# Attention scores read from the rotated operands in place, with one set of four PSUM banks

**Profile.** The page is one execution under the profiler, slowest core; times in us unless marked ns, Lnnn a source line. Parts: engine busy times, 40 slices in busy tenths (PEclk is TensorE's granted clock), DMA queues, the critical chain, the costliest instruction groups (busy, mean ns, idle before and its releaser), DMA issues. The chain is left out here.

```text
span 81.4 us, 1726 instructions
## 1 busy us (share of the span) xinstructions
PE 70.0 (86%) x638; PEld 54.3 (67%) x638; DVE 55.0 (68%) x140; ACT 40.4 (50%) x70; POOL 29.8 (37%) x67
## 2 busy tenths in 40 slices
PE   3989999999898999984999999959994998949920
PEld 1337788887588999964889886738873464236700
DVE  0360039479756999587889469944699879969370
ACT  4599201658448036452224598172053639989200
POOL 6000424442750198997002780202325320217400
PEclk9999999999999999999999999999999999999999
DMA  0999999997000299286900000000000000000034
GB/s 18 219 325 373 409 376 378 383 432 316 8 8 0 54 229 263 59 180 165 233 26 0 0 8 0 0 0 8 0 0 0 0 12 0 0 0 0 0 133 165
DMA packets 5592, 9.72 MB, mean 119 GB/s; under 512 B 592, under 2 KB 4304, under 8 KB 5328
## 3 DMA queue, kind: packets, MB, share of 16 engines
q1 hardware_dynamic: 5440, 9.55, 36.5%
q10 hardware_dynamic: 144, 0.06, 0.3%
HBM read 6.58 MB, written 0.61 MB: 88 GB/s over the span
## 5 line engine op out<-in xcount | busy, mean ns | idle before, releaser
L954 PE MATMUL ps<-wtok,xraw 128*128 128x256 f32 (+1 forms) x60 | 16.8, 437 | 0.6 <-DMA xraw<-patches 0.5
L954 PEld LDWEIGHTS ps<-wtok,xraw 128*128 128x128 f32 (+1 forms) x60 | 12.5, 215 | 4.4 <-DMA wtok<-w_tok 2.1
L365 POOL TENSOR_TENSOR rstd<-veps,minus_half 128x1 f32<-128x1 f32 (+2 forms) x9 | 5.6, 622 | 11.3 <-DVE veps L648 6.9
L640 DVE SCALAR_TENSOR_TENSOR h<-small,ps 128x256 f32<-128x256 f32 (+1 forms) x5 | 2.4, 480 | 7.8 <-PE ps L954 7.8
L500 ACT ACTIVATE xn<-h,shift,rstd 128x256 f32<-128x256 f32 (+1 forms) x5 | 3.0, 600 | 7.9 <-POOL shift L377 7.9
L729 DVE TENSOR_TENSOR rot<-act_qk,trig 128x592 f32<-128x592 f32 x8 | 5.8, 763 | 1.6 <-ACT act_qk L519 1.6
L612 ACT ACTIVATE rotT<-ps,deq 128x592 f32<-128x592 f32 x8 | 6.0, 854 | 1.6 <-DVE hmx L887 1.6
L939 PE MATMUL ps<-filler 128*128 128x512 bf16 x18 | 5.6, 449 | 1.3 <-POOL filler L348 1.3
L744 DVE TENSOR_TENSOR em<-ps,mask 74x592 f32<-74x592 f32 x8 | 5.9, 764 | 0.8 <-PE ps L1003 0.8
L365 POOL TENSOR_TENSOR rrms<-rms,minus_half 128x1 f32<-128x1 f32 (+1 forms) x4 | 2.4, 588 | 11.2 <-DVE rms L759 11.2
L397 POOL TENSOR_SCALAR w1s<-w1s,winv 128x256 f32<-128x256 f32 x8 | 5.9, 749 | 0.4 <-DVE winv L705 0.4
(11 more groups left out here) (122 smaller groups left out, 149.5 us busy)
## 6 DMA issues: line engine op xcount, KB each, us to landing
rotT<-rot SPq DMA_DIRECT2D x8, 296.0 KB, 4.1
xraw<-patches SPq DMA_DIRECT2D x3, 384.0 KB, 6.1
wq<-w_qkvu SPq DMA_DIRECT2D x2, 512.0 KB, 7.5
w1s<-w SPq DMA_DIRECT2D x1, 1024.0 KB, 10.5
w2s<-w SPq DMA_DIRECT2D x1, 1024.0 KB, 12.6
out<-y SPq DMA_DIRECT2D x4, 148.0 KB, 1.9
wtok<-w_tok SPq DMA_DIRECT2D x1, 384.0 KB, 4.5
wtok<-w_tok SPq DMA_DIRECT2D x1, 256.0 KB, 3.8
```

The source lines that it names most:

```text
L365: return nc.gpsimd.tensor_tensor(dst, src, minus_half[0:n, 0:dst.shape[1]], ALU.pow)
L954: last = nc.tensor.matmul(ps[0:n, acc_bank("tok", i), 0:D], x_tile(i)[:, k, :], wtok[:, k, :], start=k == 0, stop=k == KF - 1)
```

**Old kernel.**

| what | time, us |
|---|---|
| median of three executions | 83.67 |
| the profiled execution | 83.41 |
| its span in the profile | 81.4 |
| TensorE busy | 70.0 (86%) |
| VectorE busy | 55.0 (68%) |
| ScalarE busy | 40.4 (50%) |
| score products, 128 records | 5.8 |
| mask passes, 8 | 5.9 (764 ns each) |
| the eight transfers into `rotT`, 296 KB each, median from issue to landing | 4.1 |

**Computes.**

```python
q, k = silu(q), silu(k)                       # (16, 8 heads, 37, 32)
q = concat([q * cos(th), q * sin(th)], -1)    # th = theta * position; now 64 per head
k = concat([k * cos(th), k * sin(th)], -1)
mask = exp(slope_rate * tril)
energy = einsum("bhne,bhme->bhnm", q, k) * mask
out = einsum("bhnm,bhmd->bhnd", energy, v)
out = out * rsqrt(mean(out ** 2) + 1e-6)      # over the 256 channels
out = (u * out) @ out_w.T + out_b
```

**Modification.**

`rotT` and its eight transfers go. Each head's score is now the sum of two products of 32 rows, one of the cosine part and one of the sine part, read from `rot` where they lie; the four heads of a channel tile sit in four row groups and write to four banks, and the two channel tiles to different columns of a bank. The constant `HG` is `H // KD`, four. All four score banks are used by every pair, so a pair waits until the one before it has been masked. The mask and `em` are laid out to fit, the hidden tile `hT` lies over `rot`, and the orders of the lists of TensorE, ScalarE and VectorE change.

```diff
-        mask = sb("mask", [P, 2, NA, PN])
+        mask = sb("mask", [P, HG, KD, PN])
-        rotT = sb("rotT", [P, 2, NA, T])
-        em = sb("em", [P, 2, 2, NA, PN])
+        em = sb("em", [P, 2, HG, KD, PN])
...
-        hT = rotT[:, :, :, :].rearrange("p a b t -> p (a b) t")
+        hT = rot[:, :, :, :, :].rearrange("p a b c t -> p (a b c) t")
...
-        acc_order += [("v", 1, 2), ("v", 1, 3), ("ssq", 0)]
-        acc_order += [("u", 1, m) for m in range(KD)] + [("out", 0), ("wT", 0), ("ssq", 1), ("out", 1), ("wT", 1)]
+        acc_order += [("v", 1, 2), ("v", 1, 3)] + [("u", 1, m) for m in range(KD)]
+        acc_order += [("ssq", 0), ("out", 0), ("wT", 0), ("ssq", 1), ("out", 1), ("wT", 1)]
...
-            for hf in range(2):
-                for x in range(2):
-                    sp.wait_ge(rot_done, 4 * hf + 2 * x + 2)
-                    for c in range(2):
-                        sp.dma_start(rotT[:, x, c::2, hf * HN:(hf + 1) * HN],
-                                     rot[64 * c:64 * c + 64, x, :, :, hf * HN:(hf + 1) * HN]).then_inc(rotT_in[x][hf], 16)
...
             gate(0, 1)
             silu(1, 1, 0)
             silu(1, 1, 1)
+            gate(1, 0)
+            gate(1, 1)
             weights_round(0)
             squares(0)
             squares(1)
-            gate(1, 0)
-            gate(1, 1)
             weights_T(0)
             weights_round(1)
             weights_T(1)
...
-                V.tensor_tensor(em[0:PN, s, :, :, :].rearrange("p c a n -> p c (a n)"),
-                                ps[0:PN, B_SCORE + 2 * s:B_SCORE + 2 * s + 2, 0:NA * PN],
-                                mask[0:PN, :, :, :].rearrange("p c a n -> p c (a n)"),
+                V.tensor_tensor(em[0:PN, s, :, :, :].rearrange("p j k n -> p j (k n)"),
+                                ps[0:PN, B_SCORE:B_SCORE + HG, 0:KD * PN],
+                                mask[0:PN, :, :, :].rearrange("p j k n -> p j (k n)"),
...
             values(1, 1)
             rotate(1, 1)
             mask_scores(0)
+            values(1, 2)
+            values(1, 3)
             mask_scores(1)
+            weight_max(1, 0, 1)
             mask_scores(2)
-            values(1, 2)
             gated(0)
             mask_scores(3)
-            values(1, 3)
-            weight_max(1, 0, 1)
-            rms_stat(0)
-            gated(1)
             weight_max(1, 1, KD)
             weight_scales(1)
+            rms_stat(0)
+            mask_scores(4)
+            gated(1)
             residual(0)
-            rms_stat(1)
+            mask_scores(5)
             ln2_stats(0)
             ln2_max(0)
-            mask_scores(4)
-            mask_scores(5)
+            rms_stat(1)
+            mask_scores(6)
             residual(1)
             ln2_apply(0)
+            gated(2)
+            mask_scores(7)
             ln2_stats(1)
             ln2_max(1)
-            mask_scores(6)
             ln2_apply(1)
-            gated(2)
-            mask_scores(7)
             rms_stat(2)
             gated(3)
             residual(2)
...
             def scores(p):
                 hf = p // PAIRS
-                if p % PAIRS == 0:
-                    pe.wait_ge(rotT_in[0][hf], 32)
-                    pe.wait_ge(rotT_in[1][hf], 32)
-                if p < 2:
-                    for bank in (B_SCORE + 2 * p, B_SCORE + 2 * p + 1):
+                pe.wait_ge(rot_done, 4 * hf + 4)
+                if p == 0:
+                    for bank in range(B_SCORE, B_SCORE + HG):
                         pe.wait_ge(*acc_read(last_in_bank(bank, n_early)))
                 else:
-                    pe.wait_ge(em_done, p - 1)
+                    pe.wait_ge(em_done, p)
                 pair = slice(p * PN, (p + 1) * PN)
-                for a in range(NA):
-                    for c in range(2):
-                        rows = slice(64 * c, 64 * c + 64)
-                        last = nc.tensor.matmul(ps[0:PN, B_SCORE + 2 * (p % 2) + c, a * PN:(a + 1) * PN],
-                                                rotT[rows, 1, a, pair], rotT[rows, 0, a, pair], start=True, stop=True)
+                for k in range(KD):
+                    for cs in range(2):
+                        for j in range(HG):
+                            rows = slice(DH * j, DH * (j + 1))
+                            last = nc.tensor.matmul(ps[0:PN, B_SCORE + j, k * PN:(k + 1) * PN],
+                                                    rot[rows, 1, cs, k, pair], rot[rows, 0, cs, k, pair],
+                                                    start=cs == 0, stop=cs == 1)
                 last.then_inc(score_done, 1)
             def mix(p):
...
-                                            em[0:PN, p % 2, hd % 2, hd // 2, :], start=True, stop=True)
+                                            em[0:PN, p % 2, hd % HG, hd // HG, :], start=True, stop=True)
...
             value_proj(1, 1)
             scores(0)
+            value_proj(1, 2)
+            value_proj(1, 3)
             scores(1)
             mix(0)
+            channel_proj("u", 1, 0)
             scores(2)
-            value_proj(1, 2)
             mix(1)
+            channel_proj("u", 1, 1)
             scores(3)
-            value_proj(1, 3)
             mix(2)
             sum_squares(0)
+            out_proj(0)
+            scores(4)
             mix(3)
-            channel_proj("u", 1, 0)
-            channel_proj("u", 1, 1)
-            out_proj(0)
             transpose_weights(0)
-            scores(4)
+            scores(5)
+            mix(4)
             sum_squares(1)
-            scores(5)
             out_proj(1)
+            scores(6)
+            mix(5)
             transpose_weights(1)
-            mix(4)
-            scores(6)
+            scores(7)
             transpose_ln2(0)
-            mix(5)
+            mix(6)
             transpose_weights(2)
-            scores(7)
             transpose_ln2(1)
-            mix(6)
             sum_squares(2)
             mix(7)
             out_proj(2)
```

More of the change, by code:

```diff
@@ L53 @@
 TILE_QUARTER = [(min(P * (i + 1), T) - 1) // QN for i in range(TT)]
-NA = H // 2
+HG = H // KD
 LN_EPS, RMS_EPS, Q_EPS = 1e-5, 1e-6, 1e-8
@@ L215, in vit_block @@
         rot_done = sem("rot_done")
-        rotT_in = [[sem(f"rotT_in{x}{hf}") for hf in range(2)] for x in range(2)]
         score_done, em_done, pv_done = sem("score_done"), sem("em_done"), sem("pv_done")
@@ L485, in _ @@
             for hd in range(H):
-                nc.scalar.activation(mask[0:PN, hd % 2, hd // 2, :], cst[0:PN, S_TRIL:S_TRIL + PN], ACT.Exp,
+                nc.scalar.activation(mask[0:PN, hd % HG, hd // HG, :], cst[0:PN, S_TRIL:S_TRIL + PN], ACT.Exp,
                                      scale=cst[0:PN, S_SLOPE + hd:S_SLOPE + hd + 1]).then_inc(mask_exp, 1)
```

**Estimate beforehand.** It took TensorE, nearly full with two holes, to set the order from 35 to 55 us. Scores +1.2, wait +1.7, mask passes +0.3, less 1.0 to 1.2 and remaining slack, were given as about +1.6: 85.3 us, range 83.2 to 87.2.

**Effect.** Slower: a run takes 2.5% more time than it did.

Four executions of the changed kernel took 85.53 to 92.29 us (median 87.13), the kernel before 83.46 to 88.93 (median 83.59). The ratio is 1.0247, 95% interval [1.0208, 1.0286]; it compares the fast executions alone, 85.53 and 85.70 us after with 83.46, 83.52 and 83.67 before, while the medians of all four differ by 3.5 us.

A forecast was written before the change was run, and what follows sets the result against it.

The forecast's parts named there:

- the larger term: ScalarE's order: both gates ahead of the two w1 roundings (about 2.2 us), so the first squares come near 44.3 us.
- the scores: TensorE's score pairs: 32 records instead of 16, 0.75 to 0.95 us a pair, eight times; +1.2 us in all.
- the wait: TensorE, ready for the first sums of squares at about 43 us, waits about 1.7 us for ScalarE's squares.
- mask passes: Between score pairs, as the single set of banks puts a mask pass (about 0.7 us) there; some +0.3 us.
- the first hole: TensorE's 1.39 us idle before the first mix, mostly filled by value products; credit of 1.0 to 1.2 us.
- later slack: Remaining TensorE idle time, the 0.84 us hole before group 2's sums of squares among it; taken off without its own number.
- The transfers were waited for by nothing: The removed transfers landed near 38.2 us, the first scores reading them begin at 46.14; removal buys nothing directly.
- The other way out: Strongest opposite case: fourfold overlap costs no more, later slack swallows the wait, the filled hole decides; 83.0 us.

**Why the total was right, and which of its steps were not.**

The forecast was 85.3 us, 2% slower, and the executions compared took 85.53 and 85.7. The main cause was the one named as the larger term: with the gates ahead of the rounding of w1 on ScalarE, the first squares come late and TensorE stands still (a hole, below) for 1.97 us ahead of their sums. Moving the rounding back ahead of the gates, with nothing else changed, took that wait away. With TensorE's idle stretches filled by needless products, so that the clock stayed full, the changed order takes 48.30 us from the first scores to the end and the order with the rounding first 46.11: 2.19 us. The kernel before takes 46.43. So the changed order costs 2.19 us and all the rest of the change gains about 0.3, about 1.9 us in all; the measured ratio of 1.0247 makes 2.06 us of 83.5.

The forecast's own sum does not add up: 1.2 for the scores, 1.7 for the wait and 0.3 for mask passes, less 1.0 to 1.2 for the first hole, make +2.0 to +2.2 us, not +1.6. The missing 0.4 to 0.6 is later slack, which the sum takes off without a number.

Step by step:

- **The transfers were waited for by nothing.** Right: in neither trace did TensorE wait for one from the first scores on.
- **The wait, put at 1.7 us.** Right in kind, too small: the hole was 1.97, and it carries 2.19 us to the end. Counted from the first scores, the squares were put at 9.3 us and TensorE's being ready at 8.0; they came at 9.84 and 8.42, so both estimates were some 0.4 to 0.5 us early.
- **Scores, +1.2 us in all.** Wrong. I reckoned 0.75 to 0.95 us a pair (0.05 to 0.25 above the 0.7 of before, where the forecast has 0.1 to 0.25); it measured 0.70 against 0.69. Thirty-two records in four row groups took as long as sixteen in two: 22 ns a record instead of 43. The page "TensorEngine Tiling (Array Packing)" of the Trainium skill says under "Key Properties" that different tiles can load weights and multiply in parallel; this trace agrees, with the 0.70 us for twice the records.
- **Mask passes between pairs, +0.3.** As a cost of its own it came to nothing. TensorE waited for the first mask pass alone, 0.64 and 0.65 us in the two profiles of the kernel after and 0.34 in four variants of it (ScalarE's order put back, or fillers), and that wait is what is left of the hole of the next item.
- **Credit of 1.0 to 1.2 us for the first hole, and slack behind it.** The hole of 1.39 us that stood ahead of the first mix was credited rightly: it shrank to 0.34, by 1.05, in the variants, and by 0.74 in the kernel after itself. The slack was wrong: waits of 0.84 and 0.22 us went, but a new one of 1.50 us arose, because VectorE now reaches the second tile's LayerNorm only after the last mask pass, as its trace shows; no run put that order back. I had not followed VectorE's new order that far.

Added up as measured, scores +0.1, first hole -1.05 and later waits +0.44, the rest of the change would gain about 0.5 us; the totals show about 0.3, and 0.2 is not assigned. So the scores and masks, together some 1.4 us too dear, were balanced by a wait 0.5 us too cheap and by slack that turned into a cost. That the change loses, and loses by ScalarE's order, was foreseen; that the total came so near was luck.

The other way out that the forecast named was that four row groups cost no more than two and that later slack swallows the wait. Its first half came true, the second did not: the 2.05 us by which the first sums come later with the changed order are 2.19 us at the end. And when four needless passes held up ScalarE in the kernel before, whose scores were as ever, its first sums of squares came 2.38 us later, and its one execution at full clock was 2.2 us above the average of five unheld ones.

The step that was missing is the clock. In two profiled executions of the kernel after it fell to 1.2 GHz behind the holes of 1.97 and 1.50 us: behind both in the first, behind the second alone in the other. In the first profile the stretch from the first sums of squares to the second LayerNorm transposes took 15.40 us with the fall in it, in the second, at full clock there, 11.27. All eight timed executions of the kernel after had a mean clock of 0.887 to 0.980, those above 88 us 0.887 to 0.960; of 22 of the kernel before on two chips, 16 had 0.996 or more. The two compared ones had about 0.98, by estimate some 3.3 us at half level in a span of 83.6; where in them that lay is not recorded, so how much of the 2.06 us it made stays open, and luck has a share there too. It is not needed for a loss of that size: in the second profile the kernel after reaches the second LayerNorm transposes, still at full clock, 21.66 us behind the first scores, the kernel with the rounding first 19.34.

**What to carry to other kernels.**

When a list is reordered for one engine, follow each other engine's list to its next wait: a pass that used to fill idle time (here 2.2 us of rounding) turns into a serial delay once it stands behind something that comes later. Products of few rows need not cost more when they fill more row groups, so price them by a pair's start to the next start, not by their number. And where a stretch in which TensorE stands still can't be removed, a filler in it, a product whose result nobody uses, does not win the wait back, but it steadies the clock: with the rounding first and the hole of 1.50 us ahead of the second LayerNorm transposes filled, ten executions had a mean clock of 0.999 or more and took 81.8 to 83.86 us; of four without the filler, on another chip, which may have a share in this, two had 0.939 and 0.956, and they took 82.94 to 85.95.

**What was not expected of the hardware.**

The granted clock had two levels in these stretches, 1.00 and 0.50, that is 2.4 and 1.2 GHz, and it fell while TensorE was busy again: in the first profile of the kernel after it was full through the hole of 1.97 us and 0.94 on average over the next 2.31, then 0.50. The same hole in a second profile of the same kernel had no fall behind it, but 9.77 us at 1.00. The page "TensorE: Matmul & The Clock Gate" of the Trainium skill says, under "What's actually happening", that the gate is set by how busy the array has been of late; the filled holes agree, with 1.00 over the stretch from 34.70 to 60 us when both holes of TensorE were filled with needless products.

One pass of VectorE also moved: two rotations took 1.45 us together in six profiles and 1.75 in the two of the unchanged kernel after, whose TensorE waits 0.64 and 0.65 us for the first mask pass where the other versions with the new scores wait 0.34. The cause is open.
